# Attention's last two stores: the wait for them is moved from the end of attention into the feed-forward part

## What was changed

The semaphores of attention's two kinds of stores are now made outside the stage (`s_kept`), so they outlive it. The waits for the last two stores leave the end of `attend`. In `feed_forward` SyncE waits for them after its first loads and then raises a new semaphore, `s_attended`; ScalarE waits for that before its first load of rows, VectorE before it writes either half of `y` for the first time.

```diff
--- before.py
+++ after.py
@@ -454,7 +454,7 @@
     return (a_raw, v_raw)[n // 2][:, n % 2 * KC * 512:(n % 2 + 1) * KC * 512].rearrange("p (c n) -> p c n", c=KC)
 
 
-def attend(nc, tag, x, s_x, a_raw, v_raw, s_wqraw, x_in, x_out, xn_out, a_d, v_d, mask, ident, s_ident, y2,
+def attend(nc, tag, x, s_x, a_raw, v_raw, s_wqraw, x_in, x_out, xn_out, a_d, v_d, mask, ident, s_ident, y2, s_kept,
            zero_rows=None, kept=False, ahead=None):
 
 
@@ -545,11 +545,10 @@
         s_plo = sem("plo")
         s_o = sem("o")
         s_y = sem("y")
-        s_store = sem("store")
         s_ln2 = sem("ln2")
         s_rstd2 = sem("rstd2")
         s_xn2 = sem("xn2")
-        s_keep = sem("keep")
+        s_store, s_keep = s_kept
         s_q = sem("q")
         s_qsq = sem("qsq")
         s_qsum = sem("qsum")
@@ -627,8 +626,6 @@
                 sp.wait_ge(s_xn2, t + 1)
                 sp.dma_start(xn_out[bass.ds(t * P, P), :], xn2).then_inc(s_keep, 16)
             tiles(sp, step, not normed)
-            sp.wait_ge(s_store, 16 * (NT + 1))
-            sp.wait_ge(s_keep, 16 * (NT + 1))
             if zero_rows is not None:
                 sp.wait_ge(s_zeroed, 16 * (MAX_BLOCKS // ZERO_BLOCKS))
 
@@ -1083,7 +1080,7 @@
 
 
 def feed_forward(nc, tag, x_in, x_mid, x_out, xn_d, gate_t, sorted_d, gu, dn, ident, s_ident, y, s_add, gate_sb, s_gatew,
-                 s_first, raw, ahead):
+                 s_first, raw, s_kept, ahead):
 
     with ExitStack() as ctx:
         sb, ps, sem = names(ctx, nc, tag)
@@ -1174,6 +1171,7 @@
         s_notes = sem("notes")
         s_weights = sem("weights")
         s_spare = sem("spare")
+        s_attended = sem("attended")
         s_rawgu = sem("rawgu")
         s_rawd = sem("rawd")
         s_second = sem("second")
@@ -1343,6 +1341,9 @@
             load_down(sp, FIRST_SLOT, s_rawd, E)
             for n in range(2):
                 load_residual(n)
+            for s in s_kept:
+                sp.wait_ge(s, 16 * (NT + 1))
+            sp.sem_inc(s_attended, 1)
             for n in range(STEP_E):
                 step(n)
             for par in range(2):
@@ -1516,6 +1517,7 @@
             for c in START_ORDER[:3]:
                 gu_high(0, c)
             rows_copy(0)
+            act.wait_ge(s_attended, 1)
             load_rows(2)
             gu_high(0, START_ORDER[3])
             rows_copy(1)
@@ -1690,6 +1692,8 @@
                 dve.sem_inc(s_weights, 1)
 
             def result(n):
+                if n < 2:
+                    dve.wait_ge(s_attended, 1)
                 dve.wait_ge(s_res[n % 2], 16 * (n // 2 + 1))
                 dve.wait_ge(s_d_used, FC * (n + 1))
                 after(dve, s_store[n % 2], 16 * (n // 2))
@@ -1841,6 +1845,7 @@
             with ExitStack() as ctx:
                 gate_sb = ctx.enter_context(nc.sbuf_tensor(f"m{layer}_gate", [P, KC, E], F32))
                 raw = nc.alloc_sbuf_tensor_at(f"m{layer}_first", [P, KC - 1, 2 * F], F32, offset=SBUF_END - 4 * (KC - 1) * 2 * F)
+                s_kept = [sem(f"{name}{layer}") for name in ("stored", "kept")]
                 s_gatew, s_first = sem(f"gatew{layer}"), sem(f"first{layer}")
                 with ExitStack() as attention:
                     a_raw = attention.enter_context(nc.sbuf_tensor(f"a_raw{layer}", [P, KC * HS], F32))
@@ -1869,11 +1874,11 @@
                         sp.dma_start(gate_sb[:], w("gate_t").rearrange("(c p) e -> p c e", p=P)).then_inc(s_gatew, 16)
                         sp.dma_start(raw[:], w("gu")[E][:, 1:KC]).then_inc(s_first, 16)
                     attend(nc, f"t{layer}", tiles_x, s_x, a_raw, v_raw, s_wqraw, x_in,
-                           x_att, xn_d, a_d, v_d, mask, ident, s_ident, y,
+                           x_att, xn_d, a_d, v_d, mask, ident, s_ident, y, s_kept,
                            zero_rows=sorted_d if layer == 0 else None, kept=layer == 0, ahead=ahead)
                 feed_forward(nc, f"m{layer}", x_att, x_mid, x_out, xn_d, w("gate_t"), sorted_d,
                              w("gu"), w("dn"), ident, s_ident, y, s_add[layer], gate_sb, s_gatew,
-                             s_first, raw, None if layer else lambda sp: load_group(
+                             s_first, raw, s_kept, None if layer else lambda sp: load_group(
                                  sp, first[1], ins["ctx_t"], ins["wk1"], ins["wv1"], s_group[1]))
 
 
```

## The computation

```python
x = x + _L0_xattn_ref(_layernorm(x, axis=-1), ctx_1024, ...)
x = x + _L0_ffn_ref(_layernorm(x, axis=-1), ...)
x = x + _L1_xattn_ref(_layernorm(x, axis=-1), ctx_1024, ...)
x = x + _L1_ffn_ref(_layernorm(x, axis=-1), ...)
# inside a feed-forward part
y = jnp.einsum('tef,te,ehf->th', act, combine, down_weights)   # two experts of a token
y = y + sact @ shared_down.T                                   # the shared expert
```

## Where the time went without the edit

| what | value |
| --- | --- |
| median of three runs | 1896.01 us |
| lowest and highest | 1890.58 and 1896.13 us |
| the profiled execution's own time | 1894.29 us |
| its span | 1892.4 us |
| PE busy | 1738.1 us, 92% |
| DVE busy | 1154.8 us, 61% |
| ACT busy | 862.4 us, 46% |
| POOL busy | 787.0 us, 42% |

### One profiled run, no edit

How to read it: one execution, slowest core, us unless ns; L and a number is a source line. 1 busy time by engine, 2 the same in 40 slices (tenths; PEclk the granted TensorE clock), 3 DMA queues, 4 the chain that set the end, 5 groups by cost and what they waited for, 6 DMA issues and landing times. The chain is left out here.

```text
span 1892.4 us, 27664 instructions
## 1 busy us (share of the span) xinstructions
PE 1738.1 (92%) x9014; PEld 1507.8 (80%) x9014; DVE 1154.8 (61%) x1769; ACT 862.4 (46%) x1411; POOL 787.0 (42%) x535
## 2 busy tenths in 40 slices
PE   7859999799999999978859999999879999999995
PEld 4548777699989999966637888888769998999994
DVE  2369997335538888855636555555433543888884
ACT  1233332223218999952223232323122322999994
POOL 0034342100346888850025353434310034788884
PEclk9969999899999999989979999999989999999998
DMA  8944642597783454439863212120069678344443
GB/s 260 258 151 155 213 162 78 179 286 265 242 279 79 79 107 80 80 55 332 251 174 106 101 54 101 57 99 28 23 226 269 248 267 255 73 79 79 79 80 45
DMA packets 187811, 285.41 MB, mean 151 GB/s; under 512 B 34690, under 2 KB 80386, under 8 KB 185346
## 3 DMA queue, kind: packets, MB, share of 16 engines
q1 hardware_dynamic: 120418, 191.24, 31.2%
q0 software_dynamic: 16480, 37.37, 11.0%
q10 hardware_dynamic: 50784, 55.19, 9.5%
HBM read 171.96 MB, written 111.26 MB: 150 GB/s over the span
## 5 line engine op out<-in xcount | busy, mean ns | idle before, releaser
L1747 POOL TENSOR_TENSOR m_gu_lo<-m_w_gu,m_gu_hi 128x704 fp32r<-128x704 f32 x162 | 283.3, 1749 | 321.2 <-ACT m_gu_hi L1475 320.6
L97 PE MATMUL m_gu_ps<-m_gu_hi,m_xT 128*128 128x352 f32 (+1 forms) x1136 | 379.8, 334 | 0.0
L98 PE MATMUL m_gu_ps<-m_gu_lo,m_xT 128*128 128x352 f32 (+1 forms) x1136 | 369.5, 325 | 0.0
L99 PE MATMUL m_gu_ps<-m_gu_hi,m_xT_lo 128*128 128x352 f32 (+1 forms) x1136 | 368.9, 325 | 0.0
L1475 ACT ACTIVATE m_gu_hi<-m_w_gu 128x704 fp32r (+1 forms) x322 | 254.6, 791 | 27.8 <-PE m_gu_ps L99 19.0
L1573 DVE TENSOR_TENSOR m_gu_lo<-m_w_gu,m_gu_hi 128x704 fp32r<-128x704 f32 x160 | 191.2, 1195 | 58.9 <-ACT m_gu_hi L1475 58.5
L97 PEld LDWEIGHTS m_gu_ps<-m_gu_hi,m_xT 128*128 128x128 f32 x1136 | 215.7, 190 | 5.6
L98 PEld LDWEIGHTS m_gu_ps<-m_gu_lo,m_xT 128*128 128x128 f32 x1136 | 215.7, 190 | 5.5
L99 PEld LDWEIGHTS m_gu_ps<-m_gu_hi,m_xT_lo 128*128 128x128 f32 x1136 | 215.0, 189 | 0.0
L97 PE MATMUL m_y_ps<-m_d_hi,m_hT 128*128 128x512 f32 x426 | 169.5, 398 | 12.3 <-DVE m_hT_lo L1591 12.3
L98 PE MATMUL m_y_ps<-m_d_lo,m_hT 128*128 128x512 f32 x426 | 168.0, 394 | 0.0
(11 more groups left out here) (189 smaller groups left out, 3489.2 us busy)
## 6 DMA issues: line engine op xcount, KB each, us to landing
m_w_gu<-in_gu SPq DMA_DIRECT2D x16, 1408.0 KB, 7.7
x<-all_y SPq DMA_DIRECT2D x80, 256.0 KB, 2.2
m_src<-sorted_rows ACTq DMA_DIRECT2D x78, 256.0 KB, 3.6
m_res<-x SPq DMA_DIRECT2D x64, 256.0 KB, 4.6
m_src<-xn ACTq DMA_DIRECT2D x60, 256.0 KB, 5.1
v<-p_v_st SPq DMA_DIRECT2D x56, 256.0 KB, 4.4
a<-p_a_st ACTq DMA_DIRECT2D x56, 256.0 KB, 5.7
a_raw<-a SPq DMA_DIRECT2D x28, 512.0 KB, 6.6
```

What stands on the lines that cost most here:

```text
L97: pe.matmul(out, hi_w, hi_x, start=start, stop=False)
L98: pe.matmul(out, hi_w, lo_x, start=False, stop=False)
L99: return pe.matmul(out, lo_w, hi_x, start=False, stop=stop)
L1747: pool.tensor_tensor(gu_lo[:, c, :, 0:F], raw_gu(e, c), gu_hi[:, c, :, 0:F].bitcast(F32), ALU.subtract).then_inc(s_gulo[0], 1)
```

## Measured

About level: a run takes 0.2% less time than it did.

| | before | after |
| --- | --- | --- |
| median of 22 runs | 1892.96 us | 1889.92 us |
| lowest and highest | 1884.56 to 1899.33 us | 1882.57 to 1896.67 us |
| profiled execution, its span | 1892.4 us | 1886.8 us |
| layer 0: issue of the last store to first load | 3.24 us | 1.50 us |
| layer 1: issue of the last store to first load | 3.22 us | 1.46 us |

The ratio of after to before is 0.998, with a 95% interval of 0.9971 to 0.999. The kernel before has 22 runs here and its median is 3.05 us lower than that of the first three.

The account below looks back on a forecast made before the run. No engine works in the crossing, where SyncE waits for the last stores to land, and the gain was taken to lie on the path. 1896.01 - 3.3 = 1892.7 us, or 0.18%, between 1888 and 1897.5.

Parts of the forecast that it names:

- The size of the gain: At each attention to feed-forward boundary, landing 2.0 us less SyncE's issue 0.34 us: about 1.66 us gone, 3.3 in two layers.
- The rest of the crossing: Barrier, clearing of semaphores and entering the next block at each boundary: 1.24 and 1.22 us, which the change leaves in.
- That it lies on the path: TensorE's first transpose waits for SyncE's row load right after the crossing, so all that follows moves with the gain.
- That the moved waits cost next to nothing: In feed-forward, SyncE reaches its waits some 3.2 us in, stores landed; ScalarE's waiting load is issued only 3.9 us in.
- The strongest other way: Row and weight loads each come later by over 1.66 us, disordering routing: about 1903 us; slower by over 0.3% given 0.06.

## Review

### Why the prediction was right

**The cause.** Attention ended with SyncE waiting for its last two stores, and every engine stood at the barrier behind it. Call the step from the issue of the last store to the first load of the feed-forward part the crossing. The store of 256 KB lands 2.0 us after its issue and SyncE is busy issuing it for only 0.34 us, so some 1.7 us of each crossing were the landing. With the wait moved, the crossing fell from 3.24 to 1.50 us in layer 0 and from 3.22 to 1.46 in layer 1. That is 3.50 us in sum. The kernel became 3.8 us shorter (1.9 to 5.5, ratio of after to before 0.998). With the wait alone put back and the rest of the change kept, the crossings were 3.20 and 3.21 us and the ratio to before was 0.9997 (0.9982 to 1.0012).

**The size of the gain.** It was put at 1.66 us per layer, 2.0 less 0.34, and measured 1.74 and 1.76. The rest of the crossing, which the prediction put down to the barrier, the clearing of semaphores and entering the next block, had been sized at 1.24 and 1.22 us; after the change 1.16 and 1.13 us remain behind the issue. So both terms were off by about 0.1 us per layer, the gain too small and the rest too large by the same amount; the landing, read to a tenth of a microsecond, allows no finer split. What that rest consists of was not tried.

**That it lies on the path.** The prediction read this from TensorE's first transpose, which waits for the row load issued just behind the crossing. It is so in both layers: eight loads in a row put into one crossing lengthened it by 21.19 us in layer 0 and by 21.42 in layer 1, and the kernel took 18.9 us (14.4 to 23.5) and 18.4 us (14.4 to 22.3) more than before, where 17.4 and 17.6 would be a full pass through. The 1.7 us themselves were followed for 170 us: VectorE's 23rd result of the shared expert came 171.53 us behind attention's last store before and 169.87 after in layer 0, and 172.07 and 170.51 in layer 1. From there to the 32nd and last result the time varied from 65.29 to 70.80 us over two layers of five kernels; that the 1.7 us pass through this as well is inferred from the long delays and the 3.8 us, not shown.

**That the moved waits cost next to nothing.** ScalarE's load of the third tile follows the first transpose by 1.19 us where it was 1.13, in both layers. SyncE's wait, placed behind seven transfers of the new stage, comes after the stores have landed; its next load, of weights that are needed much later, went out 0.08 us later against the loads ahead of it in layer 0 and 0.40 us later in layer 1. The gap itself was 0.12 and 0.46 us; in three more kernels with the same waits it was 0.12 to 0.14 us in both layers, so the 0.46 is that of one execution. VectorE's wait, which the prediction does not price, stands before a result that comes some 20 us into the stage in both kernels (at 366.7 us behind a first load at 346.92 before, at 362.6 behind 342.81 after), when the stores have long landed.

**The strongest other way** was that loads sent while the stores are still moving come later. They did not: from the row load's issue to the first transpose it was 2.79 us before and 2.74 after in layer 0, 3.65 and 3.71 in layer 1.

**The predicted time** of 1892.7 us was the first three runs' median less 3.3 us. The 22 runs of the kernel before have a median of 1892.96 us instead of 1896.01, and the result is 1889.92 us: the difference was sized well, its starting point was 3.05 us too high. The range, which allowed for the spread of the runs, holds it.

**Order and landing.** The Trainium skill, in "DMA: Bandwidth & Descriptors", section "Rules for kernel authors", says that a transfer which reads what an earlier one wrote has to wait for the earlier one's completion, whatever queue both are on. The change keeps to that: it moves the wait ahead of the first accesses that can meet the last two stores, and only loads of other tiles and of weights pass them. The same page of the Trainium skill, in "Anatomy of one DMA — SWDGE (gpsimd) path", puts a transfer's fixed cost at about 2.0 us, most of it the receipt of the write, and its fit, for transfers that GpSimd issues, adds bytes over 436 GB/s; for 256 KB that is an estimate of 2.6 us. The transfers here are issued by SyncE: eight loads of 256 KB, sent one at a time, landed in 2.6 and 2.7 us (medians of eight, in layer 0 and layer 1), close to it; the store of 256 KB landed in 2.0 us, and for it the trace decides.

### What to carry to other kernels

At the end of a stage, look at the step from the last store's issue to the next stage's first transfer: where a barrier stands behind a wait for a landing, all engines pay for it, and the wait can move to the first access that touches the same bytes or buffer. Take the gain as the landing less the time in which the waiting engine was still issuing, here 1.7 of 3.2 us. A gain that small is smaller than the spread of whole runs, so confirm it in the length of the step itself, follow it to a mark ahead of the first wait that varies, here some 170 us on, and show that the step counts by making it some twenty microseconds longer.

### What the runs showed that was not expected

Work that is the same in number of instructions takes a different time from one execution to the next: the stretch ahead of the change took 343.68 us before and 341.31 after, and the one from layer 0's first feed-forward load to layer 1's last store between 1027.65 and 1033.90 us in the traces of five kernels. The difference is not spread evenly. From the first load to VectorE's 23rd result of the shared expert the five agree within 0.45 us in either layer (168.07 to 168.44 us, and 168.85 to 169.30); the nine results behind it, three or four of which wait for their residual loads, took 65.29 to 70.80 us, and what makes them vary was not tried. The granted clock of TensorE over the middle stretch was 0.97 in all five, but a hundredth of 1030 us is 10 us, so at two decimals this neither shows nor excludes a part of the clock. The difference of two spans, 5.6 us, would have overstated the 3.50 us that the change made at the crossings.
